# Idle products at three waits of TensorE, and a root one step later, in a two-layer model kernel

## The diff under test

`rstd2` of ScalarE goes from tick 16 to tick 18, which is behind the exponentials of the next global step. TensorE gets `keep_busy(n)`: it waits until the bank of the next score chunk is free and then writes n products of 128x512 into it, which nobody reads; the next score overwrites them. It stands ahead of the local output product (`o1_0`, 2 products), of the transposes of the quantized rows (`qT`, 2) and of the second half of the recurrence inputs (`u1_0`, 1).

```
-    "rstd2": 16, "xn2": 19, ...
+    "rstd2": 18, "xn2": 19, ...
...
+            next_chunk = []
+
+            def keep_busy(n):
+
+                s, kind, c = next_chunk
+                if c < NCHUNK[kind]:
+                    if exp_done.was(s, kind, max(c - 2, 0)):
+                        pe.wait_ge(exp_done.sem, exp_done.at(s, kind, max(c - 2, 0)))
+                    for _ in range(n):
+                        mm(score[c % 3][:, :], ident[:, :], bT[0][:, :, :].rearrange("p k d -> p (k d)"), start=True, stop=True)
...
                         chunk[0] += 1
+                        next_chunk[:] = [s, kind, chunk[0]]
...
                     if n == 0:
+                        if kind and s < NSEQ - 1:
+                            keep_busy(2)
                         wait_taken(pe, s, *[f"a{kind}_{k}" for k in range(KT)], then=f"o{kind}_0")
...
                 yield TICK["qT"]
+                if came(s, 2):
+                    keep_busy(2)
                 pe.wait_ge(q_int_ready.sem, q_int_ready.at(s))
...
                 yield TICK["u1_0"]
+                if s < NSEQ - 2:
+                    keep_busy(1)
                 recurrence_inputs(s, 1)
```

## The program it belongs to

```
xn = layernorm(x)
y  = xn + global_attn(rmsnorm(xn))         # causal, 16 heads of 16
s  = y + local_attn(rmsnorm(y))            # window of 64
x  = x + s * silu(quantize4(xn @ H) @ ternary(weight).T)
xn = layernorm(x)                          # the second normalization
s  = (recurrence(xn @ B) @ C).real + xn * D_skip
x  = x + s * silu(experts(xn))             # top 1 of 8, with capacity
```

## Where the time went without the edit

| what | value |
|---|---|
| time, three runs | 4833.69, 4835.44, 4835.74 us; median 4835.44 |
| the profiled execution | 4837.02 us, span 4835.3 us |
| busy, share of the span | TensorE 86%, VectorE 64%, ScalarE 48%, GpSimd 47% |
| granted clock of TensorE, 1000 to 3500 us (turns) | 0.92 |
| granted clock of TensorE, 3620 to 4800 us (experts) | 0.99 |
| TensorE's waits, 1500 to 2700 us, for: ScalarE's exponentials | 85.2 us in 47 waits |
| ... the copied attention rows (L890 for VectorE L1528) | 34.5 us in 11 |
| ... the work bank that the quantization frees (L1050 for VectorE L1568) | 20.5 us in 11 |
| ... the quantized rows (L1022 for VectorE L1576) | 19.8 us in 10 |

### Its profile

How to read it: one execution, slowest core, us unless ns; L and a number is a source line. 1 busy time by engine, 2 the same in 40 slices (tenths; PEclk the granted TensorE clock), 3 DMA queues, 4 the chain that set the end, 5 groups by cost and what they waited for, 6 DMA issues and landing times. The chain is left out here.

```text
span 4835.3 us, 71467 instructions
## 1 busy us (share of the span) xinstructions
PE 4180.7 (86%) x25352; PEld 2434.3 (50%) x25352; DVE 3072.6 (64%) x5652; ACT 2319.2 (48%) x5098; POOL 2264.5 (47%) x2578
## 2 busy tenths in 40 slices
PE   5888888888888888888888888888859999999997
PEld 3444444444444444444444444444436666666665
DVE  6577777766777777776677777777553444343333
ACT  4655555555555555555555555555512333333332
POOL 2444454444444455454444445544434545555554
PEclk7999999999999999999999999999979999999999
DMA  9200000000000000000000000000014444444442
GB/s 306 63 31 23 25 25 23 23 23 32 23 26 28 23 27 23 23 23 30 24 23 27 27 23 27 23 23 23 23 44 135 126 123 126 131 131 127 116 129 67
DMA packets 237863, 277.88 MB, mean 57 GB/s; under 512 B 33549, under 2 KB 216911, under 8 KB 237520
## 3 DMA queue, kind: packets, MB, share of 16 engines
q1 hardware_dynamic: 202192, 197.48, 13.4%
q0 software_dynamic: 35328, 75.89, 5.9%
HBM read 167.43 MB, written 126.75 MB: 61 GB/s over the span
## 5 line engine op out<-in xcount | busy, mean ns | idle before, releaser
L1228 ACT ACTIVATE probs_all<-score 128x384 f32<-128x384 f32 (+2 forms) x2560 | 1109.7, 503 | 980.6 <-PE score L938 972.8
L766 POOL TENSOR_SCALAR_AFFINE_SELECT probs_all<-probs_all 128x512 f32<-128x512 f32 x1024 | 737.3, 720 | 1754.9 <-ACT probs_all L1228 1697.9
L938 PE MATMUL score<-qT,kT 64*128 64x384 f16 (+2 forms) x2560 | 570.8, 357 | 249.3 <-ACT probs_all L1228 237.7
L965 PE MATMUL work<-probs_all,v_sb 128*32 128x192 f32 (+4 forms) x8192 | 665.4, 399 | 14.1 <-POOL probs_all L773 13.3
L938 PEld LDWEIGHTS score<-qT,kT 64*128 64x128 f16 x2560 | 161.8, 93 | 750.9 <-ACT probs_all L1228 393.7
L890 PE MATMUL work<-wo,attnT 128*128 128x256 f32 x1024 | 294.3, 438 | 103.3 <-DVE attnT L1528 103.3
L773 POOL TENSOR_SCALAR_AFFINE_SELECT probs_all<-probs_all 128x512 f32<-128x512 f32 (+1 forms) x512 | 338.1, 660 | 66.2
L1050 PE MATMUL work<-zT,bT 128*128 128x512 f32 x512 | 272.7, 670 | 52.3 <-DVE xT L1568 51.9
L890 PEld LDWEIGHTS work<-wo,attnT 128*128 128x128 f32 x1024 | 210.9, 217 | 161.0 <-DVE attnT L1528 116.0
L1141 PE MATMUL work<-ropetmps,probs_all 128*128 128x256 f32 x1280 | 281.4, 381 | 4.8 <-DVE probs_all L1858 2.9
L1141 PE MATMUL work<-qx,probs_all 128*128 128x256 f32 x1280 | 281.4, 381 | 4.8 <-DVE probs_all L1858 2.9
(11 more groups left out here) (262 smaller groups left out, 8242.3 us busy)
## 6 DMA issues: line engine op xcount, KB each, us to landing
slots<-zeros SPq DMA_DIRECT2D x72, 520.0 KB, 9.4
x_in<-in_x SPq DMA_DIRECT2D x32, 512.0 KB, 4.4
x<-in_x SPq DMA_DIRECT2D x32, 512.0 KB, 3.9
kept_x<-x SPq DMA_DIRECT2D x32, 512.0 KB, 2.9
kept_s<-s_out SPq DMA_DIRECT2D x32, 512.0 KB, 3.0
xn<-slots SPq DMA_DIRECT2D x20, 520.0 KB, 3.9
qk<-slots SPq DMA_DIRECT2D x20, 520.0 KB, 4.0
qT<-in_W SPq DMA_DIRECT2D x8, 1024.0 KB, 6.9
```

The costliest lines, as they stand in the source:

```text
L766: tri = pool.affine_select(out=pr[:, :, 0:P], in_=pr[:, :, 0:P], compare_op=ALU.is_ge, fill=0.0, base=0, pattern=[[0, GH], [1, P]], channe ...
L938: mm(score[c % 3][:, 0:heads * w].rearrange("p (h w) -> p h w", h=heads), kT[kind][rows_, kb, g // 2, :], qT[kind][rows_, at:at + heads, k ...
L965: last = mm(bank(name)[32 * j:32 * j + 32, kb * P:kb * P + w], v_sb[2 if kind else b][:, kb, 2 * (g // 2) + j % 2, :], pr[:, j, :], start= ...
L1228: f(pr[:, h0:h0 + 2 * heads - 1:2, :], score[chunk % 3][:, 0:heads * w].rearrange("p (h w) -> p h w", h=heads), ACT.Exp, scale=HD ** -0.5) ...
```

## A guess before measuring

VectorE was taken to set the pace from before the second normalization to the local keys; 1.2 to 2.4 us gained, 1.0 lost, perhaps 0.2 of clock: about 0.8 us in 32 turns, 25 us, so 4810 us, between 4770 and 4848.

## On the chip

The edit cost 1.8% of the run time.

The change made the kernel slower: 4919.96 us median (4913.72 to 4924.66, four runs) against 4835.59 us, a ratio of 1.0175, 95% interval 1.0163 to 1.0188. That is 84 us more. The span of the profiled execution is 4912.0 us; TensorE is busy 88% of it, against 86% before.

What follows compares the result with a forecast made beforehand.

Steps and rivals of the forecast that it cites:

- the price of the idle products: TensorE: about 0.5 us each; the two ahead of o1_0 put 1.0 us a turn on VectorE's chain, others cost little.
- the gain of the moved root: Second normalization: with the root one step later, transposes start earlier; at most 2.4 us a turn, half if the clock drops.
- What bounds the turn: From before the second normalization until the local keys are ready: VectorE sets the pace, TensorE idles because data are late.
- the first half of the mechanism: ScalarE's root one step later: four exponentials come first, so TensorE's 4.16 us stall for a score bank should mostly go.
- 0.2 for the clock elsewhere: Outside the root's stretch: perhaps 0.2 us a turn gained from the clock.
- The strongest way to the other side: Transposes: new short idles keep clock low, gain nothing, o1_0 products cost 32 us, 4867 us; slower by over 0.2%: 0.19.

## Looking back

### Why the prediction was wrong

It forecast a gain of 25 us, 4810 us, and the kernel took 4919.96 us. Two terms of its sum failed: the price of the idle products and the gain of the moved root.

**What bounds the turn: right up to the normalized rows, and not behind them.** The prediction held that VectorE sets the pace until the local keys are ready. VectorE does work without a gap from the local output product to the normalized rows, and TensorE's waits for the quantized rows and for their work bank are waits for VectorE: with the idle products in those two waits alone the kernel took 4826.21 us, a ratio of 0.9992 (0.9975 to 1.0009), no difference that can be told, though the granted clock rose from 0.92 to 0.94. But behind the normalized rows VectorE stands for TensorE's transposes: 2.88 us for those of the second normalization and 1.50 for those of the local keys before the change, 1.46 and 3.18 after it. These are VectorE's lines for the local keys, before and then after:

```profile
2119.47 0.69 DVE L1495 COPY kT<-work 128x512 f32<-128x512 f32 x1 [1.50 <-PE work L908]
```

```profile
2163.99 0.69 DVE L1513 COPY kT<-work 128x512 f32<-128x512 f32 x1 [3.18 <-PE work L919]
```

From 1000 to 3500 us the first of these waits fell from 55.8 to 31.2 us in all, and the second rose from 33.0 to 69.0: what the whole change gained at the one it lost at the other.

**The price of an idle product: mis-sized, a step that failed.** The prediction took 0.5 us for one, reading a line with "x4" and 1.98 us as four products. That line holds four records of two products: the source makes two products of float32 there, and the trace shows two records for each. One costs 0.86 us: two of them start at 2137.37 and the local output product behind them at 2139.09. The place was read rightly: TensorE did not wait there, and VectorE did, for that very output product. What the two products put on VectorE's chain was 1.72 us a turn and not 1.0. The Trainium skill, page "FP8 and Floating Point Precision", section "TensorE Precision Notes", says that true FP32 takes four passes through the array; an estimate from that, 4 x 512 columns at 2.4 GHz, is 0.85 us, and the trace agrees with 0.86.

**The main cause of the loss, shown:** the two idle products ahead of the local output product make VectorE wait 2.57 instead of 0.86 us a turn for it, in the 30 turns that have them, and VectorE's chain to the second normalization starts so much later. Alone, with the root at its old place, they cost 62 us (4896.81 us, ratio 1.0129). Taken out of the whole change they give back 72 of 84 us (4847.6 us). And put some five microseconds later, behind the last product for which VectorE waits there, the same number of them costs nothing: 4827.07 us, ratio 0.9987 (0.9978 to 0.9997). 30 x 1.72 is 52 us. The 10 us over that, with the root at its old place, were not taken apart. With the root moved as well there are 20 us over it, and in that kernel the step from the transposes of the second normalization to those of the local keys took 6.53 us in the mean with these two products and 5.44 without them, low clock being rarer without; why was not settled.

**The gain of the moved root: the first half of the mechanism was right and the sum was not; this is the larger miss.** The exponentials do come first, and TensorE's stall falls from 4.16 to 0.36 us. But the prediction counted 1.2 to 2.4 us a turn of it, 38 to 77 us in 32 turns. (The 0.8 us a turn that it sums to is the middle of these less 1.0, without its 0.2 for the clock elsewhere.) With the root moved alone the kernel took 4841.92 us, 8 us more than before. In its own stretch, from the local output product to the transposes of the local keys, the turn gained 24.0 - 22.8 = 1.2 us, the lower end. It lost 1.1 us in the local projections of another stretch, 13.3 for 12.1 us, where the work is the same; the prediction's sum has no loss of that size in any other stretch. There the clock is lower behind the same wait for exponentials. In the whole change this stretch was granted 0.68 in one turn, and 1.00 in a turn of before, in this order; each line here gives the stretch, its length, the busy times of TensorE, weight loads, VectorE, ScalarE and GpSimd, and then the clock:

```profile
2123.60:2129.00 5.40, 5.40 (x22) 2.56 (x22) 0.00 (x0) 3.20 (x9) 1.27 (x2) 0.68 0.01 3
```

```profile
2191.80:2197.00 5.20, 5.20 (x33) 2.42 (x33) 0.68 (x2) 4.04 (x11) 1.27 (x2) 1.00 0.01 3
```

The idle ahead is 2.18 us in the one and 2.17 in the other. The clock was low there in 22 of 24 turns with the whole change, in 22 with the root moved alone and in 3 before. Why was not settled.

**The strongest way to the other side: the nearest to what came, at half its price.** It said that new short idles around the transposes keep the clock low, that the gain falls to nothing, and that the products then cost 32 us, 4867 us. The idles came: 1.53 us ahead of the first global projection and 0.64 ahead of the transposes. The kernel before had one long stall there. The same view of the stretch around the transposes, after and then before:

```profile
2151.50:2165.50 14.00, 11.83 (x58) 7.03 (x54) 9.22 (x20) 9.05 (x18) 2.48 (x3) 0.63 0.24 75
```

```profile
2107.60:2121.00 13.40, 11.74 (x65) 7.03 (x65) 8.99 (x17) 11.05 (x23) 1.98 (x3) 0.75 0.18 59
```

That those two idles, taken together, were what let the clock fall was shown by filling them. With the root moved and no idle product at all, the first global projection was slow in all 28 turns (2.2 to 2.9 us), and the step from the transposes to the local keys took 4.02 us in half of the turns and 5.59 to 6.70 in the others. With idle products in these two waits alone the projection took 1.53 us and the step 4.02 in every turn. The stretch from the local output product to the local keys then took 21.8 us, 2.2 less than before the change, near the prediction's upper end. Yet the kernel took 4828.1 us, 14 less than with the root alone and 4 less than before (ratio 0.9988, 0.9978 to 0.9997). So the low clock at the transposes is only a part of why the gain failed; most of the rest was lost again in the local projections, which took 13.5 us here for 12.1 before.

### What to carry to other kernels

The idle products that were free here stood in a wait of TensorE for VectorE, or ahead of a long wait of TensorE, with nothing between for which VectorE was waiting. Look in the trace for such a wait, and ask which engine is waiting for what stands behind the filler. Ahead of the product that VectorE waited for, filler was paid in full, even with a stall of 4 us on TensorE a little later. Price filler by start to start of what follows it, and count products in the source, since the records of a float32 product came in twos here.

### What was not expected of the hardware

A wait of about 2.2 us ahead of the local projections was followed by full clock in 21 of 24 turns of the kernel before (8.36 us from the projections' start to the transposes of the local attention) and by a low one in 20 to 24 of 24 turns of each kernel with the root moved (9.69 us); what TensorE did in the 18 us ahead was the same in the three turns compared, one of the whole change and two of before, of which one was slow. The Trainium skill, page "TensorE: Matmul & The Clock Gate", section "HAM oscillation — how this bites in real kernels", tells of waits for transfers between groups of products, some 3 to 5 us each, that let the clock fall, so that each group starts slowly. The trace shows the same in kind with shorter waits: 0.63 of full clock was granted over 14 us around waits of 1.53 and 0.64 us. What decides between two waits of equal length no run here shows.
